# Opening of a recommendation tower in groups of five fields

### What does this kernel compute?

```python
e = jnp.stack([tbl_0[ids[:, 0]], ..., tbl_38[ids[:, 38]]], axis=1)   # 2048 x 39 x 16
...
x0 = xk = e
for idx, (W, b) in enumerate(params):            # W: 39 x fk x 128, fk = 39, 64, 64
    z = jnp.einsum('bhd,bkd,hks->bsd', x0, xk, W) + b[None, :, None]
    z = jax.nn.relu(z)
    if idx != n_layers - 1:
        half = z.shape[1] // 2
        xk = z[:, :half, :]
        direct.append(z[:, half:, :])
    else:
        direct.append(z)
logit = jnp.sum(jnp.concatenate(direct, axis=1), axis=-1)
...
h = jnp.concatenate([z, dense_ctx], axis=1)
h = jnp.maximum(h @ W_top1 + b_top1, 0.0)
h = jnp.maximum(h @ W_top2 + b_top2, 0.0)
y = h @ W_top3
```

### Which lines change?

Block 0 is looked up in eight groups of up to five fields, in the order 0-4, 20-24, 5-9, 25-29, and so on. Each group is transposed, read to its own part of x_first (part of prod), and written to scratch when it is there; every two groups the copies of five tiles of each half are made for slots 0 and 1, and tiles are loaded. The rows are ordered in two stages, after three and after four pairs of groups. In the later blocks the transposes stand eight steps later, and the write to scratch directly ahead of the row ordering. Block 1 has 20 of its lookups ahead of the steps instead of 24; the other 19 lie in the steps of slots 0 and 1 (before: 15, in steps 0 to 14).

```diff
 def x_steps(n):
-    return 4 * STEPS * n - 2 * STEPS - 3, 4 * STEPS * n - 2 * STEPS
+    return 4 * STEPS * n - 2 * STEPS + 5, 4 * STEPS * n - 2 * STEPS + 8
...
+GROUPS = [range(T12 * a + 5 * c, min(T12 * a + 5 * c + 5, F0)) for c in range(4) for a in range(2)]
+WRAPPED = X_ROWS - F0
+
+ORDERED = {2: [(0, 15), (T12, T12 + 15), (F0, F0 + 15), (F0 + T12, X_ROWS)],
+           3: [(15, T12), (T12 + 15, F0), (F0 + 15, F0 + T12)]}
...
-EARLY = 24
+EARLY = 20
+
+MORE = (STEPS, STEPS + 2, STEPS + 6, 2 * STEPS)
...
     if n == 1:
-        return [max(f - EARLY, 0) for f in range(F0)]
+        late = [FIRST[1] + i for i in range(4)]
+        late += [t for t in range(STEPS, x_steps(1)[0] - 4) for _ in range(LOOKUPS_IN_STEP[t % STEPS] + (t in MORE))]
+        return [0] * EARLY + late[:F0 - EARLY]
...
+        x_first = prod[:, 2].rearrange("p t c -> p (t c)")
+        first_banks = [side, y[1], y[2], z[0]]
...
+            def first_to_scratch(c):
+
+                for a in range(2):
+                    i = 2 * c + a
+                    sp.wait_ge(first_read, i + 1)
+                    f, rows = GROUPS[i][0], len(GROUPS[i]) * D
+                    here = x_first[0:rows, i * 128:(i + 1) * 128]
+                    sp.dma_start(scratch[0, f * D:f * D + rows], here).then_inc(first_out[c], 16)
+                    again = min(rows, (WRAPPED - f) * D)
+                    if again > 0:
+                        sp.dma_start(scratch[0, (F0 + f) * D:(F0 + f) * D + again], x_first[0:again, i * 128:(i + 1) * 128]
+                                     ).then_inc(first_out[c], 16)
+
+            def first_landed(c):
+                sp.wait_ge(first_out[c], 16 * (3 + (c == 0)))
+
+            def order_first(c):
+                for begin, end in ORDERED.get(c, ()):
+                    to = rows_dram[0].rearrange("q r c -> r q c")[begin:end]
+                    sp.dma_start(to, by_block(0)[begin:end]).then_inc(rows_out, 16)
+
+            def copy_first(q, c):
+                for a in range(2):
+                    t = slice(5 * c, 5 * c + 5)
+                    half = by_block(0)[a * T12:(a + 1) * T12, q][t].unsqueeze(0).to_broadcast([COPIES, 5, C])
+                    to = copies[0, q, a * COPIES:(a + 1) * COPIES].rearrange("k (t c) -> k t c", c=C)[:, t]
+                    sp.dma_start(to, half).then_inc(copies_out[q], 16)
...
-            x_to_scratch(0)
+            for c in range(3):
+                first_to_scratch(c)
+                first_landed(c)
+                copy_first(0, c)
+                order_first(c)
+                copy_first(1, c)
+                load_x(0, c)
+                if c == 0:
+                    sp.wait_ge(low_weights, 3)
+                if c < 2:
+                    load_x(1, c)
+            first_to_scratch(3)
             load_ids(2)
-            sp.wait_ge(x_out, 16 * X_WRITES)
+            for c in range(4):
+                first_landed(c)
             load_rep(0)
             for i in range(3):
                 load_first_rot(i)
-            copy_rows(0, 0)
-            for c in range(4):
-                load_x(0, c)
-            order_rows(0)
-            copy_rows(0, 1)
+            copy_first(0, 3)
+            load_x(0, 3)
+            order_first(3)
+            copy_first(1, 3)
             for g in range(SLOTS):
...
                 if g + 1 < SLOTS:
                     load_rep(g + 1)
                     load_rot(g + 1)
-                if g % 4 == 2 and g + 2 < SLOTS:
-                    n = (g + 2) // 4
-                    x_to_scratch(n)
-                    if n + 2 < BT:
-                        load_ids(n + 2)
                 if g > 0:
                     load_x(g, 2)
                     load_x(g, 3)
                 if g + 1 < SLOTS:
-                    if g == 0:
-                        sp.wait_ge(low_weights, 3)
-                    load_x(g + 1, 0)
-                    load_x(g + 1, 1)
+                    if g > 0:
+                        load_x(g + 1, 0)
+                        load_x(g + 1, 1)
                 if g + 2 < SLOTS:
                     n, q = (g + 2) // 4, (g + 2) % 4
                     if q == 0:
+                        x_to_scratch(n)
+                        if n + 2 < BT:
+                            load_ids(n + 2)
                         order_rows(n)
                     copy_rows(n, q)
...
+            def first_side(i):
+                act.wait_ge(first_turned, i + 1)
+                rows = len(GROUPS[i]) * D
+                nc.scalar.activation(x_first[0:rows, i * 128:(i + 1) * 128], first_banks[i % 4][0:rows, 0:128],
+                                     ACT.Copy).then_inc(first_read, 1)
+
+            first_side(0)
             act.wait_ge(weights_in, 16 * 9)
...
+            for i in range(1, len(GROUPS)):
+                first_side(i)
             act.wait_ge(pads, 1)
-            x_side(0, 0, 1)
-            x_side(0, 1, 2)
             copy_x0(0)
...
             pe.wait_ge(ident_in, 16)
-            x_side(0, 0, 1)
-            x_side(0, 1, 2)
+            for i, fields in enumerate(GROUPS):
+                pe.wait_ge(first_gathered[i], 16 * len(fields))
+
+                if i > 3:
+                    pe.wait_ge(first_read, i - 3)
+                rows = len(fields) * D
+                nc.tensor.transpose(first_banks[i % 4][0:rows, 0:128], emb[:, 0, fields[0] * D:fields[0] * D + rows],
+                                    ident[:]).then_inc(first_turned, 1)
+            pe.wait_ge(first_read, len(GROUPS))
```

More of the change, by code:

```diff
@@ L102, in x_steps @@
 def x_steps(n):
-    return 4 * STEPS * n - 2 * STEPS - 3, 4 * STEPS * n - 2 * STEPS
+    return 4 * STEPS * n - 2 * STEPS + 5, 4 * STEPS * n - 2 * STEPS + 8
 SIDES = sorted([(at, "x", n, i) for n in range(1, BT) for i, at in enumerate(x_steps(n))]
                + [(4 * STEPS * n + at, "top", n, i) for n in range(BT) for i, at in enumerate(TOP_AT)])
-SIDE_OF = {s[0]: (place + 3, *s[1:]) for place, s in enumerate(SIDES)}
+SIDE_OF = {s[0]: (place + 1, *s[1:]) for place, s in enumerate(SIDES)}
 assert len(SIDE_OF) == len(SIDES)
 def side_count(kind, n, i):
-    if kind == "x" and n == 0:
-        return i + 1
     return next(place for place, *rest in SIDE_OF.values() if rest == [kind, n, i])
+GROUPS = [range(T12 * a + 5 * c, min(T12 * a + 5 * c + 5, F0)) for c in range(4) for a in range(2)]
+WRAPPED = X_ROWS - F0
+ORDERED = {2: [(0, 15), (T12, T12 + 15), (F0, F0 + 15), (F0 + T12, X_ROWS)],
+           3: [(15, T12), (T12 + 15, F0), (F0 + 15, F0 + T12)]}
 LOOKUPS_IN_STEP = (1, 2, 1, 0, 1, 1, 1, 1, 1, 1, 0)
-EARLY = 24
+EARLY = 20
+MORE = (STEPS, STEPS + 2, STEPS + 6, 2 * STEPS)
 def lookup_steps(n):
     if n == 1:
-        return [max(f - EARLY, 0) for f in range(F0)]
+        late = [FIRST[1] + i for i in range(4)]
+        late += [t for t in range(STEPS, x_steps(1)[0] - 4) for _ in range(LOOKUPS_IN_STEP[t % STEPS] + (t in MORE))]
+        return [0] * EARLY + late[:F0 - EARLY]
     begin, end = x_steps(n - 1)[0] - 4, x_steps(n)[0] - 4
@@ L206, in build @@
         gathered = [sem(f"gathered{b}") for b in range(2)]
+        first_gathered = [sem(f"first_gathered{i}") for i in range(len(GROUPS))]
+        first_turned = sem("first_turned")
+        first_read = sem("first_read")
+        first_out = [sem(f"first_out{c}") for c in range(4)]
         ident_in = sem("ident_in")
@@ L257, in by_block, with copied @@
                 return scratch[n].rearrange("(r q e) s -> r q (e s)", q=DQ, e=DQ)
+            def first_to_scratch(c):
[21 more added lines that the diff above has]
+                    sp.dma_start(to, half).then_inc(copies_out[q], 16)
+            def copied(g, c):
+                n, q = g // 4, g % 4
+                if n == 0 and q < 2:
+                    return 32 * (c + 1 if q == 0 or c < 2 else 4)
+                return 32 * (n + (4 if q < 2 else 1))
             def order_rows(n):
-                sp.wait_ge(x_out, (n + 1) * 16 * X_WRITES)
+                sp.wait_ge(x_out, n * 16 * X_WRITES)
                 sp.dma_start(rows_dram[n].rearrange("q r c -> r q c"), by_block(n)).then_inc(rows_out, 16)
@@ L275, in load_rep @@
                     if g % 4 == 0 or g == 1:
-                        sp.wait_ge(rows_out, (g // 4 + 1) * 16)
+                        sp.wait_ge(rows_out, (g // 4 + sum(map(len, ORDERED.values()))) * 16)
                     rows = rows_dram[g // 4, g % 4, 0:F0]
@@ L303, in load_x @@
                         sp.wait_ge(mult_d, d_chunks(t))
-                if c == 0:
-                    sp.wait_ge(copies_out[g % 4], (g // 4 + 1) * 16 * 2)
+                if c == 0 or g < 2:
+                    sp.wait_ge(copies_out[g % 4], copied(g, c))
                 rows = copies[g // 4, g % 4, :, 5 * c * C:5 * (c + 1) * C]
@@ L371, in lookup @@
             def lookup(n, f):
+                done = gathered[n % 2] if n else first_gathered[next(i for i, fs in enumerate(GROUPS) if f in fs)]
                 nc.gpsimd.indirect_dma_start(
```

(18 more changed lines are left out.)

### What did one profiled run look like?

One profiled execution on the slowest core, in us unless ns is written; L12 is line 12 of the kernel. 1 busy time (PEld: TensorE's weight loads), 2 busy tenths in 40 slices (PEclk: granted clock), 3 DMA queues, 4 the chain that ended last, 5 costly groups with the idle time before them and its releaser, 6 DMA issues.

```text
span 2549.0 us, 26634 instructions
## 1 busy us (share of the span) xinstructions
PE 2407.9 (94%) x8848; PEld 1575.7 (62%) x8848; DVE 2324.0 (91%) x1749; ACT 1430.8 (56%) x1689; POOL 2050.8 (80%) x1812
## 2 busy tenths in 40 slices
PE   0499999999999999999999999999999999999998
PEld 0265666666666566666666666666666657566665
DVE  1399999999999999999999999999999999999996
ACT  1155555556565565565555555555656556556554
POOL 7578888888888888888888888888888888866654
PEclk9899999999999999999999999999999999999998
DMA  3888888988988888988988988898898898888771
GB/s 94 203 211 226 205 226 209 221 217 215 225 203 221 213 208 217 221 218 209 224 213 213 227 203 225 210 221 214 218 224 206 226 220 205 215 221 216 205 174 42
DMA packets 120823, 527.95 MB, mean 207 GB/s; under 512 B 21390, under 2 KB 47134, under 8 KB 80289
## 3 DMA queue, kind: packets, MB, share of 16 engines
q1 hardware_dynamic: 100684, 521.08, 80.9%
q0 software_dynamic: 19968, 5.15, 2.6%
q10 hardware_dynamic: 32, 0.01, 0.0%
HBM read 518.29 MB, written 57.68 MB: 226 GB/s over the span
## 4 chain that ended last, share of the span: by engine, by line
PE 51%; DVE 30%; issue 11%; DMA 6%; POOL 2%; SPq 1%; ACT 0%; DVEq 0%; POOLq 0%; ACTq 0%
PE z L675 19%; DVE prod L578 17%; DVE low L594 11%; PE z L691 10%; PE z L685 9%; PE z L684 9%; DMA xs<-copies 4%; DVE pp L586 2%; POOL emb L372 1%; PE side L656 1%; DMA rows_dram<-scratch 1%; PE side L650 1%; PE side L652 1%; PE side L651 1%; DMA x_rot<-rows_dram 1%
## 5 line engine op out<-in xcount | busy, mean ns | idle before, releaser
L385 POOL TENSOR_TENSOR low<-prod,high 128x512 fp32r<-128x512 f32 x1024 | 1298.3, 1291 | 339.5 <-ACT high L509 321.9
L513 ACT ACTIVATE high<-pp 128x1024 fp32r<-128x1024 f32 x512 | 525.5, 1026 | 497.0 <-DVE pp L586 494.1
L509 ACT ACTIVATE high<-prod 128x1024 fp32r<-128x1024 f32 x512 | 541.9, 1058 | 345.0 <-DVE prod L578 335.2
L372 POOL DMA_INDIRECT emb<-in_tbl,ids_sb x624 | 594.8, 953 | 134.8 <-issue 101.8
L594 DVE TENSOR_TENSOR low<-pp,high 128x1024 fp32r<-128x1024 f32 x512 | 623.2, 1217 | 2.2 <-ACT high L513 2.2
L578 DVE TENSOR_TENSOR prod<-xa,y 128x1536 f32<-128x1536 f32 x256 | 447.7, 1749 | 99.3 <-PE z L675 82.3
L684 PE MATMUL z<-high,w1h 128*128 128x512 f32 x1024 | 514.2, 502 | 1.8 <-ACT high L509 1.8
L684 PE MATMUL z<-high,w2h 128*128 128x512 f32 x1024 | 507.0, 495 | 0.0
L578 DVE TENSOR_TENSOR prod<-xs,y 128x1536 f32<-128x1536 f32 x256 | 447.4, 1747 | 8.9 <-DMA xs<-copies 8.8
L675 PE MATMUL z<-prod,w0f 128*128 128x512 f32 x896 | 401.0, 596 | 18.5 <-DVE prod L578 18.5
L685 PE MATMUL z<-high,w1l 128*128 128x512 f32 x1024 | 403.7, 394 | 0.0
(11 more groups left out here) (46 smaller groups left out, 1778.0 us busy)
## 6 DMA issues: line engine op xcount, KB each, us to landing
xa<-copies SPq DMA_DIRECT2D x128, 1280.0 KB, 16.8
xs<-copies SPq DMA_DIRECT2D x128, 1280.0 KB, 10.8
x_rot<-rows_dram SPq DMA_DIRECT2D x63, 1638.0 KB
copies<-scratch SPq DMA_DIRECT2D x128, 320.0 KB
x_rep<-rows_dram SPq DMA_DIRECT2D x63, 234.0 KB
emb<-in_tbl,ids_sb POOLq DMA_INDIRECT x624
rows_dram<-scratch SPq DMA_DIRECT2D x16, 480.0 KB, 22.3
scratch<-x_t SPq DMA_DIRECT2D x16, 256.0 KB, 8.4
```

Of the source, the lines that this page charges most:

```text
L372: nc.gpsimd.indirect_dma_start(emb[:, n % 2, f * D:(f + 1) * D], None, tables[f], bass.IndirectOffsetOnAxis(ids_sb[:, n % 2, f:f + 1], 0)) ...
L385: ins = nc.gpsimd.tensor_tensor(low[:, k % RING_L, i], prod[:, k % RING_S, nf + i], high[:, k % RING_H, i].bitcast(FP32), ALU.subtract)
L509: nc.scalar.activation(high[:, k % RING_H, 0:np_], prod[:, k % RING_S, nf:nf + np_], ACT.Copy).then_inc(high_p, 1)
L513: nc.scalar.activation(high[:, k % RING_H, np_:np_ + nd], pp[:, 0:nd], ACT.Copy).then_inc(high_d, 1)
```

### How fast was the old version?

| what | us |
| --- | --- |
| median of 3 runs | 2546.31 |
| profiled execution, and its span | 2550.8, 2549.0 |
| busy: PE, DVE, POOL, ACT | 2407.9, 2324.0, 2050.8, 1430.8 |
| first product of layer 0, slot 0 | 71.93 |
| first product of layer 1, slot 0 | 90.28 |
| steady slot (xs loads at 369.22 and 406.75) | 37.53 |
| steady, first layer-1 product to next slot's first product (335.57 to 351.79) | 16.22 |
| block 2: first write to scratch | 320.20 |

### What was predicted before the run?

VectorE and TensorE were taken to fill each 37.5 us slot, after an opening bound by a chain of transfers. From 2546 us, minus 12 for the opening, plus 2 for lookups, later blocks near nothing: about 2536 us, range 2519 to 2553.

### Faster or slower?

New time over old: 1.0541, so slower.

The changed kernel takes 2684.67 us (median, 2681.07 to 2689.11) against 2547.01 us (2544.57 to 2549.74) for the kernel before: a ratio of 1.0541, 95% interval 1.0521 to 1.0561, so about 138 us slower. The profiled execution has a span of 2681.3 us.

A forecast was written before the change was run, and what follows sets the result against it.

The forecast's parts named there:

- in all near nothing: Later blocks: x_rot and xs tiles land just about when needed, 0 to 2 us on each of 15 blocks.
- the xs loads: Later blocks: loads stay at 369.22 us, behind x_rot; their tiles land just about when needed.
- the write is issued: Later blocks: the write to scratch moves from 320 to about 353 us.
- the ordering lands: Later blocks: with the queue drained, row ordering takes some 5 us instead of 22.
- x_rot is issued: Later blocks: x_rot goes out near 364 us instead of 360.78.
- 2565 us as the worst: Way to slower: late x_rot pushes xs 2 us past need per block, 30 us, outweighing 12; slower 0.17.
- The opening: Start of kernel: tile loads and most ordering leave the chain; slot 1 starts at about 111 us, 12 us gained.
- The write was estimated to land at 71 us: Opening: the last group's write, behind five tile loads and three round trips, lands near 71 us, not 59.4.
- slot 0 began: Opening: the first product comes near 84 us, against 71.93 before.
- The 10.95 us from the first product to the hidden row: Slot 0: the hidden row follows the first product by 10.95 us, at 95 us.
- the four steps of layer 1: Slot 0: four layer-1 steps take 16.2 us, after which slot 1 starts at about 111 us.
- GpSimd's lookups for block 1: Slot 1: fifteen lookups beside sixteen low parts cost about 2 us on GpSimd.

### Why was the prediction wrong?

The forecast was 2536 us, a small gain; the kernel took 2684.67 us against 2547.01.

**The main cause: moving the transposes of the later blocks made TensorE wait for a PSUM bank.** With that shift alone (the transposes eight steps later, the write to scratch directly ahead of the row ordering), on the old opening, the kernel took 2690.7 us in one run; with the new opening kept and the shift undone from block 2 on, 2547.0 against 2547.6 us. In the profiled executions the loss stands in 14 blocks: two slots of each rose, most often from 38.2 and 37.5 to 41.8 and 43.3 us, 136 us in all.

**The term that was missing: the shared PSUM bank.** The prediction followed the moved transposes through the queue of transfers and put "in all near nothing" on the later blocks. It never asked what else uses the bank that they write. The transposes and the top network's matmuls share it, each group may write only when ScalarE has read the one before, and ScalarE reads two steps later. Before, the groups stood three steps apart; after, one or two. So TensorE, in program order, stood still for 4.05 and 2.24 us in block 1 (101.8 us over the kernel), and VectorE then waited 141.5 us for TensorE's products, against 4.7 before. With the top network's last three groups moved on by the same eight steps these waits vanished and the time fell to 2640.5 us; with nothing moved, but the bank read one step sooner, the waits for the transposes' read fell from 88.4 to 30.1 us and the time to 2638.1.

**The term that was mis-sized: the xs loads.** These bring field rows that VectorE multiplies in layers 1 and 2; x_rot, for layer 0, goes ahead of them in the same queue. The prediction saw that the later write brings x_rot nearer to the xs loads, and had most of the times right: in the changed kernel the write is issued at 352.74 us (forecast 353), the ordering lands in about 4.4 us (forecast 5 instead of 22), x_rot is issued at 363.74 (forecast 364). It then put 0 to 2 us a block on xs landing late, and named 2565 us as the worst. With the bank's waits gone, VectorE waited 7.0 us a block for xs on average, 105.6 us in all: in block 1's last slot the loads went out at the same time as before (369.04 us), but the ordering, the copies and 1638 KB of x_rot had gone into the same queue within the 10 us ahead of them, and xs took 19.7 and 21.5 us to land instead of some 10.4. With that x_rot load cut to 3 of 117 partitions besides, the xs waits came to 3.2 us and the time to 2544.3 us. The prediction gives no sum for the queue ahead of xs, so which part of its figure failed stays open in part. One part is seen in the kernel with the bank's waits gone: between 355 and 365 us, as the write waited to land and then the ordering, the transfer engines were only 0.71 and 0.55 busy and moved 160 and 167 GB/s, against 0.97 and 0.75 and 235 and 249 GB/s before. That is some 0.8 MB less, by my estimate 3.5 us at the 225 GB/s that they moved from 380 to 390 us.

The Trainium skill (DMA: Bandwidth & Descriptors, Queues, rings and completion order) says that each engine consumes a queue's descriptors in ring order, though a later one may finish its write before an earlier one. The trace agrees as far as it goes: xs took 19.7 and 21.5 us with the whole of x_rot 4.25 us ahead of it, and 9.7 to 12.4 us with x_rot nearly left out; the small writes of the opening landed 9 to 13 us after issue behind the tile loads, and in 1.83 us with none ahead.

**The two costs did not add.** In the changed kernel the xs waits were only 6.6 us, because the bank's waits held VectorE back, and with it the issue of the xs loads, which wait for VectorE: in block 1's last slot they went out at 376.14 us, 12.4 us behind x_rot, instead of 4.25 us behind it with the top network's groups moved on. One stall gave the transfers the time that they lacked. So removing the bank's waits gave back 44 of 138 us, and removing the xs waits too gave back all of it.

**The opening: right in kind, too large.** Tile loads ahead of the last write in one queue, slot 0 later, slot 1 sooner: all this came. The write was estimated to land at 71 us and landed at 82, as three writes in turn waited 13.29, 12.60 and 9.16 us behind tile loads; slot 0 began at 90.96 us (forecast 84), slot 1 at 118.0 (forecast 111, before 123.3). The gain was 5.3 us, not 12. The 10.95 us from the first product to the hidden row were 12.0, the four steps of layer 1 were 15.0 us (forecast 16.2), and GpSimd's lookups for block 1 cost slot 1 nothing (37.5 us; forecast 2 us lost).

### What carries over to other kernels?

When work is moved in a static schedule, list every buffer that it holds and who else writes there; groups that share one PSUM bank need more than the reader's lag between them, or the writing engine stands still in program order. Here the reader came two steps later: groups three steps apart cost next to nothing, the pair two steps apart ahead of the transposes 13.4 us over the kernel, the pairs behind a transpose one step apart 57.0 and 31.4 us. A transfer that waits for its data does not only arrive late: it moves the queue's work in front of the next load, so ask what lands last, not what is issued last. And a stall can hide another: after removing one, look for the wait that takes its place before counting the gain.

### What did the runs show of the hardware?

Behind the stalls the granted clock of TensorE fell, so that its next matmuls took longer. In the changed kernel (start:end, length, busy time and count of PE, PEld, DVE, ACT and POOL, granted clock, share of the transfer engines, GB/s):

```profile
345.00:353.00 8.00, 5.76 (x26) 4.00 (x25) 7.93 (x7) 5.44 (x7) 7.57 (x7) 1.00 0.92 199
353.00:357.00 4.00, 4.00 (x12) 2.54 (x10) 1.28 (x2) 0.27 (x1) 3.40 (x4) 0.61 0.48 133
```

TensorE had waited 2.24 us just before 352.76. In the 4 us behind that the granted clock was 0.61 on average: it stood at 0.50, the lower of its two levels (1.2 of 2.4 GHz), from 354 to 357 us, and a 128x512 matmul of the split parts took 0.63 us instead of 0.39 to 0.40. Behind the wait of 4.05 us it stood at 0.50 from 338 to 340 us. The xs waits do the same: with the top network's groups moved on, VectorE waited 7.66 us for xs, TensorE had nothing to do from 385 to 390 us, and its granted clock was 0.50 from 390 to 394 us. The kernel before had a granted clock of 1.00 from 351.8 to 390 us. Over the whole span the mean granted clock was 0.982 after and 0.992 before. How much of the 138 us the slower matmuls make up was not separated from the waits.
